# Task towers with the tower weights stationary, and each task's second unit as seven products

**Profile.** The page is one execution under the profiler, slowest core; times in us unless marked ns, Lnnn a source line. Parts: engine busy times, 40 slices in busy tenths (PEclk is TensorE's granted clock), DMA queues, the critical chain, the costliest instruction groups (busy, mean ns, idle before and its releaser), DMA issues.

```text
span 1617.8 us, 18929 instructions
## 1 busy us (share of the span) xinstructions
PE 1602.4 (99%) x7120; PEld 1326.5 (82%) x7120; DVE 1250.3 (77%) x1640; ACT 798.7 (49%) x885; POOL 1025.9 (63%) x304
## 2 busy tenths in 40 slices
PE   8999999999999999999999999999999999999999
PEld 6888888877888888888888888888888888888887
DVE  7888888988778879887787798776878769666651
ACT  6566656645555555555555565555556323222220
POOL 5678878997876978887768788766778402020000
PEclk9999999999999999999999999999999999999999
DMA  7888988787767654765676557669656795324320
GB/s 261 265 249 260 354 260 269 257 241 264 236 251 254 226 205 160 282 207 188 250 273 219 191 181 260 209 216 296 242 202 190 199 218 142 105 81 114 92 65 2
DMA packets 114716, 341.16 MB, mean 211 GB/s; under 512 B 9408, under 2 KB 77120, under 8 KB 77632
## 3 DMA queue, kind: packets, MB, share of 16 engines
q1 hardware_dynamic: 111472, 320.28, 58.8%
q0 software_dynamic: 2592, 18.88, 6.0%
q10 hardware_dynamic: 560, 0.79, 0.2%
HBM read 273.81 MB, written 71.34 MB: 213 GB/s over the span
## 4 chain that ended last, share of the span: by engine, by line
PE 91%; DVE 3%; issue 2%; POOL 1%; DMA 1%; ACT 1%; DVEq 0%; SPq 0%; ACTq 0%
PE bank_b L817 17%; PE bank_b L819 17%; PE bank_b L821 17%; PE bank_e L817 8%; PE bank_e L819 8%; PE bank_e L821 8%; PE bank_a L817 5%; PE bank_a L819 5%; PE bank_a L821 5%; DVE gated L1067 2%; DMA blocks<-gated 1%; POOL right_low L541 1%; POOL left_low L534 1%; DVE left_low L1009 0%; PE bank_b L879 0%
## 5 line engine op out<-in xcount | busy, mean ns | idle before, releaser
L541 POOL TENSOR_TENSOR right_low<-raw,right_high 128x2048 fp32r<-128x2048 f32 (+1 forms) x231 | 893.9, 3901 | 382.3 <-ACT right_high L620 382.3
L817 PE MATMUL bank_b<-right_high,left_high 128*128 128x512 f32 x1280 | 498.7, 390 | 1.7 <-ACT terms L684 1.5
L819 PE MATMUL bank_b<-right_low,left_high 128*128 128x512 f32 x1280 | 498.0, 389 | 0.0
L821 PE MATMUL bank_b<-right_high,left_low 128*128 128x512 f32 x1280 | 498.0, 389 | 0.0
L620 ACT ACTIVATE right_high<-raw 128x2048 fp32r<-128x2048 f32 (+1 forms) x237 | 399.0, 1701 | 51.8 <-PE bank_e L821 37.7
L817 PEld LDWEIGHTS bank_b<-right_high,left_high 128*128 128x128 f32 x1280 | 240.2, 188 | 52.8 <-ACT terms L684 2.4
L821 PEld LDWEIGHTS bank_b<-right_high,left_low 128*128 128x128 f32 x1280 | 240.2, 188 | 50.0
L819 PEld LDWEIGHTS bank_b<-right_low,left_high 128*128 128x128 f32 x1280 | 240.3, 188 | 49.5
L1067 DVE SCALAR_TENSOR_TENSOR gated<-bank_a,gate,gated 128x512 f32<-128x512 f32 x384 | 257.0, 742 | 3.9 <-ACT bank_a L669 3.2
L817 PE MATMUL bank_e<-right_high,left_high 128*128 128x512 f32 x640 | 249.4, 390 | 1.6 <-issue 1.2
L821 PE MATMUL bank_e<-right_high,left_low 128*128 128x512 f32 x640 | 249.0, 389 | 0.0
(11 more groups left out here) (74 smaller groups left out, 1481.9 us busy)
## 6 DMA issues: line engine op xcount, KB each, us to landing
raw<-spare SPq DMA_DIRECT2D x96, 1024.0 KB, 4.8
raw<-we SPq DMA_DIRECT2D x93, 1024.0 KB, 5.4
blocks<-gated SPq DMA_DIRECT2D x32, 1024.0 KB, 8.7
x_raw<-blocks SPq DMA_DIRECT2D x256, 128.0 KB, 2.8
spare<-x_raw SPq DMA_DIRECT2D x18, 1024.0 KB, 6.3
spare<-raw SPq DMA_DIRECT2D x11, 1024.0 KB, 6.6
raw<-wt SPq DMA_DIRECT2D x32, 256.0 KB, 6.1
raw<-we POOLq DMA_DIRECT2D x7, 1024.0 KB, 8.3
```

The costliest lines, as they stand in the source:

```text
L541: nc.gpsimd.tensor_tensor(right_low[b][:, k, :], slots[slot(m)][:, k, :], right_high[b][:, k, :].bitcast(F32), ALU.subtract).then_inc(low_ ...
L817: nc.tensor.matmul(bank[:, :], lhs_high[:, k, :], right_high[b][:, k, :], start=opens and k == 0, stop=False, skip_group_check=not opens)
L819: nc.tensor.matmul(bank[:, :], lhs_high[:, k, :], right_low[b][:, k, :], start=False, stop=False, skip_group_check=not opens)
L821: last = nc.tensor.matmul(bank[:, :], lhs_low[:, k, :], right_high[b][:, k, :], start=False, stop=k == KQ - 1, skip_group_check=not opens)
```

**Timings so far.**

| | before |
|---|---|
| time, median of 3 runs | 1621.42 us |
| profiled execution, its own time | 1619.96 us |
| its span | 1617.8 us |
| TensorE clock granted, mean | 0.999 |
| PE busy | 1602.4 us (99%), 7120 matmuls |
| VectorE (DVE) busy | 1250.3 us (77%) |
| ScalarE (ACT) busy | 798.7 us (49%) |
| GpSimd (POOL) busy | 1025.9 us (63%) |
| chain that ended last | PE 91%, DVE 3%, issue 2%, POOL 1%, DMA 1%, ACT 1% |

**Computes.**

```python
B, D, H, E, T, HT = (2048, 1024, 1024, 8, 4, 512)   # rows, in, expert out, experts, tasks, tower
expert_out = jax.nn.relu(jnp.einsum('bd,ehd->bhe', x, We))
gate = jax.nn.softmax(jnp.einsum('bd,ted->bet', x, Wg), axis=1)
gated = jnp.einsum('bhe,bet->bht', expert_out, gate)
h1 = jax.nn.relu(jnp.einsum('bht,tkh->bkt', gated, Wt1))
out = jnp.einsum('bkt,tk->bt', h1, Wt2)
```

**Modification.** The towers' operands change places. The stationary operand is now wt1, split into high and low parts in the buffers of the rows, and the moving operand is a turned 128x2048 block of `gated`, read by TensorE in a strided order. A task has two units: the first (chunks 0 and 1) is 16 block products as in the first step, the second (chunks 2 and 3) is seven block products in 14 jobs with the sums S1 to S4 of wt1 and T1 to T4 of `gated` blocks made by VectorE. The hidden units now lie along partitions, so ScalarE takes relu, VectorE adds the four hidden tiles weighted with wt2 into one 128x512 tile for each chunk, turns it and reduces it; at the end TensorE adds four groups of partitions in fp32 with columns of a unit matrix, and VectorE copies the answer before the store. GpSimd makes the low parts of the other 8 of a task's 11 moving blocks. VectorE's and ScalarE's lists are ordered anew. A task's blocks come to the chip in 1 MB loads.

```diff
+
+
+TOWER_FIRST = (OF_W12, OF_W22, OF_W11, OF_W21)
+TOWER_PLACE = {W11: FREE1, T3: FREE1, T1: FREE0, W22: FREE2, T2: OF_W12, W21: OF_W21, T4: OF_W21}
+TOWER_RIGHTS = QUARTERS + 7
...
         def low_on_dve(m):
-            if not FIRST <= m < EXPERT_RIGHTS:
+            if m >= EXPERT_RIGHTS:
+                return (m - EXPERT_RIGHTS) % TOWER_RIGHTS in (2, 3, QUARTERS + W22)
+            if m < FIRST:
                 return False
             S, j = step_of(m)
...
+                        c, kh = {W11: (2, 0), W21: (2, 1), T1: (3, 0), W22: (3, 1)}[n - QUARTERS]
+                    for i in range(TILES):
+                        sp.wait_ge(gated_out[i], gated_outs(c, 1))
                     for q in range(P // B):
-                        at = t * P + (2 * kh + q // 2) * B
-                        sp.dma_start(flat(raw[b])[q * B:(q + 1) * B, :],
-                                     wt1_rows[at:at + B, q % 2 * KQ * N:(q % 2 + 1) * KQ * N]).then_inc(raw_in[b], 16)
+                        at = t * N + q * P
+                        sp.dma_start(flat(slots[b])[q * B:(q + 1) * B, :].rearrange("r (a n) -> r a n", n=P),
+                                     blocks[c, kh, :, at:at + P].rearrange("(a r) n -> r a n", r=B)
+                                     ).then_inc(raw_in[b], 16)
                     return
                 S, j = step_of(m)
                 s = turn_of(S)
...
+            def load_wt1(t, kh):
+                for q in range(P // B):
+                    at = t * P + (2 * kh + q // 2) * B
+                    sp.dma_start(flat(x_raw[kh])[q * B:(q + 1) * B, :],
+                                 wt1_rows[at:at + B, q % 2 * KQ * N:(q % 2 + 1) * KQ * N]).then_inc(x_in[kh], 16)
...
+            def load_sums_blocks(t, j):
+                if t == 0:
+                    sp.wait_ge(gated_out[TOWER_PLACE[j] - FREE0], gated_outs(CHUNKS - 1, 1))
+                else:
+                    wait_low(sp, tower_right(t - 1, QUARTERS + {T1: T1, W22: W22, W11: T3}[j]))
+                    sp.wait_ge(tower_sums_made, tower_sum(t - 1, T2))
+                load(tower_right(t, QUARTERS + j))
...
+            for t in range(TASKS):
+                wait_low(sp, tower_right(t, 3))
+                load(tower_right(t, QUARTERS + W21))
+                if t + 1 == TASKS:
+                    continue
+                for n in (1, 2):
+                    wait_low(sp, tower_right(t, n))
+                    load(tower_right(t + 1, n))
+                wait_left_low(sp, CHUNKS + t, A22)
+                wait_left_low(sp, CHUNKS + t, S4)
+                load_wt1(t + 1, 1)
+                sp.wait_ge(sums_made, sums(CHUNKS + t, S3))
+                load_wt1(t + 1, 0)
+                load_sums_blocks(t + 1, T1)
+                wait_low(sp, tower_right(t, QUARTERS + T2))
+                sp.wait_ge(tower_sums_made, tower_sum(t, T4))
+                load(tower_right(t + 1, 0))
+                load_sums_blocks(t + 1, W22)
+                load_sums_blocks(t + 1, W11)
+                wait_low(sp, tower_right(t, QUARTERS + T4))
+                load(tower_right(t + 1, 3))
+            sp.wait_ge(answered, 2)
...
+        def unit_banks(t):
+            return {C11: bank_b[t % 2], C21: bank_a, C12: bank_e, C22: bank_b[1 - t % 2]}
...
+            def unit_relu(t, k, h):
+                o, i = OF_W21 if k in (C11, C21) else OF_W22, h if k in (C11, C12) else 2 + h
+                act.wait_ge(job_done, first_unit_job(t, o, i))
+                relu_of(unit_banks(t)[k][h])
...
+            def of_rows(tile, k, turned_rows):
+                if not turned_rows:
+                    return tile[:, k, :]
+                return tile[:, :, :].rearrange("p k n -> p (k n)").rearrange("p (a k r) -> p k a r", k=KQ, r=B)[:, k, :, :]
+
+            def product(bank, lhs_high, lhs_low, b, opens, waits=None, turned_rows=False):
+                to = bank[:, :].rearrange("p (a r) -> p a r", r=B) if turned_rows else bank[:, :]
                 for k in range(KQ):
                     if waits:
                         waits(k)
-                    nc.tensor.matmul(bank[:, :], lhs_high[:, k, :], right_high[b][:, k, :],
...
+                    high_part, low_part = (of_rows(tile[b], k, turned_rows) for tile in (right_high, right_low))
+                    nc.tensor.matmul(to, lhs_high[:, k, :], high_part,
                                      start=opens and k == 0, stop=False, skip_group_check=not opens)
-                    nc.tensor.matmul(bank[:, :], lhs_high[:, k, :], right_low[b][:, k, :],
+                    nc.tensor.matmul(to, lhs_high[:, k, :], low_part,
                                      start=False, stop=False, skip_group_check=not opens)
-                    last = nc.tensor.matmul(bank[:, :], lhs_low[:, k, :], right_high[b][:, k, :],
...
-            def tower_unit(g):
-                t, c, i = tower(g)
...
-                        wait_low(pe, m)
-                    ks = slice(kh * KQ, (kh + 1) * KQ)
-                    last = product(bank, gt_high[g % PRODUCTS][:, ks, :], gt_low[g % PRODUCTS][:, ks, :], m % RING,
-                                   kh == 0)
...
+            def tower_job(t, j, h, bank, opens_bank):
+                m = tower_right(t, QUARTERS + j)
+                rows = slice(h * P, (h + 1) * P)
+                if h == 0:
+                    wait_low(pe, m)
+                    wait_left_low(pe, CHUNKS + t, j)
+                product(bank, left_high[j][:, :, rows], left_low[j][:, :, rows], m % RING, opens_bank,
+                        turned_rows=True).then_inc(job_done, 1)
+
+            def first_unit(t):
+                S, L = unit(t, 0), CHUNKS + t
+                for o in range(QUARTERS):
+                    for i in range(TILES):
+                        k, h = ((C11, C21) if o < 2 else (C12, C22))[i // 2], i % 2
+                        j = LEFT_OF_QUARTER[o][i // 2]
+                        m = tower_right(t, o)
+                        if i == 0:
+                            wait_low(pe, m)
+                        if o < 2 and h == 0:
+                            wait_left_low(pe, L, j)
+                        if o in (OF_W11, OF_W12):
+                            if k == C11:
+                                wait_seen(pe, ALL_STEPS - 2 if t == 0 else S - 2, C21 if t == 0 else C22, h)
+                            else:
+                                wait_seen(pe, S - 1, {C21: C22, C12: C12, C22: C21}[k], h)
+                        rows = slice(h * P, (h + 1) * P)
+                        product(unit_banks(t)[k][h], left_high[left_of(j)][:, :, rows], left_low[left_of(j)][:, :, rows],
+                                m % RING, o in (OF_W11, OF_W12), turned_rows=True).then_inc(job_done, 1)
+
+            def second_unit(t):
...
+            def second_unit(t):
+                S, bank = unit(t, 1), v_bank(unit(t, 1))
+                for h in range(2):
+                    wait_seen(pe, S - 1, C11, h)
+                    tower_job(t, 0, h, bank[h], True)
+                for h in range(2):
+                    wait_seen(pe, S - 1, C21, h)
...
+                    pe.wait_ge(p1_copied, step(S, h))
+                    tower_job(t, 3, h, bank[h], False)
+                for h in range(2):
...
+                    pe.wait_ge(p5_copied, step(S, h))
+                    tower_job(t, 5, h, bank_e[h], False)
+                for h in range(2):
...
+            def fold_results():
+                pe.wait_ge(unit_made, 1)
+                pe.wait_ge(unit_reduced, TASKS * CHUNKS)
+                for q in range(P // B):
+                    for n in range(2):
+                        last = nc.tensor.matmul(bank_a[n][0:B, 0:HALF_RESULTS], unit_matrix[:, q * B:(q + 1) * B],
+                                                results[n], start=q == 0, stop=q == P // B - 1)
+                last.then_inc(folded, 1)
...
-                tower_unit(g)
+            for t in range(TASKS):
+                first_unit(t)
+                second_unit(t)
+            fold_results()
...
-            def turn(g):
-                b = g % RING
-                dve.wait_ge(gt_in[b], (g // RING + 1) * (P // B) * 16)
-                nc.vector.transpose(gt_raw[b], gt_raw[b]).then_inc(gt_turned, 1)
-
...
-            def gt_lows(g):
...
-                    dve.wait_ge(gt_high_made, g * HALVES + kh + 1)
-                    ks = slice(kh * KQ, (kh + 1) * KQ)
-                    last = nc.vector.tensor_tensor(
-                        gt_low[g % PRODUCTS][:, ks, :].rearrange(rows, i=B),
-                        gt_raw[g % RING][:, kh * N:(kh + 1) * N].rearrange("p (q k i) -> p q k i", q=P // B, i=B),
-                        gt_high[g % PRODUCTS][:, ks, :].bitcast(F32).rearrange(rows, i=B), ALU.subtract)
-                last.then_inc(gt_low_made, 1)
-
-            def head(g):
-                t, c, i = tower(g)
-                bank = tower_banks[g % 8]
-                at = c * TURNS + i * TASKS + t
```

(190 more changed lines are left out.)

240 lines of the change are left out of this document (159 added, 81 removed).

**Estimate beforehand.** The prediction took TensorE to bound the kernel throughout. From 1621.4 us it subtracted 21.7 for fewer matmuls and added 8 for waits and 4 for the end, giving 1611.7 us; it predicted 1611 us, range 1601 to 1629.

**Outcome.** The edit hardly moved the run time (+0.5%).

| | before | after |
|---|---|---|
| time, median | 1621.39 us (4 runs, 1621.1 to 1622.52) | 1630.18 us (4 runs, 1627.44 to 1632.62) |
| ratio to before | 1 | 1.005, 95% interval 1.0037 to 1.0062 |
| profiled execution, its own time | 1619.96 us | 1632.62 us |
| its span | 1617.8 us | 1630.8 us |
| granted clock, mean | 0.999 | 0.997 |

The change made the kernel 8.8 us slower by the medians.

The account below looks back on a forecast made before the run.

Parts of the forecast that it names:

- 96 matmuls less, 21.7 us: Towers: a task's 384 matmuls become 192 plus 168; at the old pace of 0.2264 us, 96 fewer save 21.7 us.
- if a moving operand read in strides streams as fast: Towers: condition on the 21.7 us saving, that TensorE's strided read keeps 0.2264 us a matmul; no cost given.
- the other side: Towers: VectorE's 128x1024 operations take 2.8 to 3.75 us, TensorE waits 36 us, about 1640 us; slower by over 0.2%: 0.18.
- TensorE kept fed but for 2 us a task, 8 us in all: Towers: VectorE has no room on average, so TensorE was expected to wait 2 us a task, adding 8 us.
- VectorE's list was priced at about 81 us a task: Towers: VectorE's turns, heads, sums, low parts and reductions make about 81 us, against 81.5 us of matmuls a task.
- VectorE against GpSimd on SBUF: Towers: with GpSimd less busy, VectorE's 128x1024 sums and low parts take 1.8 us, not 2.8 to 3.75.
- The end, 4 us more: After the last tower matmul: relu, head, turn, reduction, eight small matmuls, copy and store in sequence add about 4 us.

**Why the prediction was wrong.**

The prediction was 1611 us, 1601 to 1629, faster with a chance of 0.74; measured were 1630.18 us, slower than 1621.39.

1. **96 matmuls less, 21.7 us: right in number, but the pace did not hold, and that is the main cause of the slower kernel.** The sum kept 0.2264 us a matmul "if a moving operand read in strides streams as fast", and no row bore on it. Read as the change reads it, in 16 runs of 32 columns, it streams at 0.2367 us from start to start in place of 0.2267, and over 1440 matmuls that takes back 14.4 us. With the moving blocks read in straight order (and so on the wrong columns), the instructions else the same, the kernel took 1621.2 us, level with before (0.9997); with the same 16 runs put into the towers of the kernel before, that one took 1636.4 us against 1622.1. In both runs the form in which the 512 neighbouring PSUM columns are written changed along with the read, so which of the two views costs the 0.0100 us is open. The condition was named and given no price, and the one sentence for the other side was spent on VectorE.

   The Trainium skill, page "SBUF — State Buffer", section "Door 1: The DMA port swizzle", says that accesses which stay in a 16-byte line run at full bandwidth and each crossing to a new line costs. A run of 32 fp32 columns is eight full lines, so by that rule this read would cost what the straight one does. The measured 0.0100 us a matmul differs, and the measurement decides; read in 8 runs of 64 columns a matmul took 0.2267 us, as the rule has it.

2. **TensorE kept fed but for 2 us a task, 8 us in all: the total nearly, by luck, the place wrong.** It lost 11.3 us, all in the first 65 us of the towers and none in the three later tasks. VectorE's list was priced at about 81 us a task; in the 85 us that the second and the third task each took it was 77.8 and 76.4 us busy, and TensorE never waited. The average hid that the first task's second unit has two more turns ahead of it and sits right behind the last expert step, with VectorE busy for 48.4 of the 50 us from 1300. There TensorE waited 7.1 us for the low part of one block (W21), which VectorE turned late and GpSimd finished late. Cutting the two extra turns to 32 of their 2048 columns brought the change from 1630.2 to 1625.3 us.

3. **VectorE against GpSimd on SBUF: the mechanism right, the size put on the wrong instructions.** The sums and low parts of 128x1024, put at 1.8 us, took 1.44. The block sums of 128x2048, put at 2.7, took 3.8 to 4.4 us where a low part of GpSimd ran beside them and 2.25 to 2.3 us elsewhere, and the low part took up to 6.8 us in place of 4.75. With GpSimd's low parts of the first task cut to 32 of each 512 columns, on top of the straight read, the sum took 2.35 us and the kernel 1613.2 us against 1621.2. The Trainium skill, page "SBUF — State Buffer", section "SBUF: two separate sides", describes one port pair that these two engines take in turns for a whole instruction, which a VectorE operation on two SBUF inputs needs against a GpSimd operation that reads SBUF; the trace agrees: GpSimd's first half of W21's low part took 2.36 us, as alone, the sum that began 0.12 us behind it took 4.39 us, and GpSimd's second half took 4.4 us.

4. **The clock was left out of the sum.** Behind the 7 us wait the granted clock was 0.50 for 4.6 us (the 1.2 GHz level), and matmuls started 0.43 us apart, about 2 us lost. A stall can cost more than its length.

5. **The end, 4 us more: measured 6.3.** The 16 recorded fp32 matmuls that fold the partitions took 3.5 us from 1624.9, and two copies and a store came behind; before, VectorE's one reduction and the store had followed the last matmul, 2.8 us in all.

6. **The way to the other side** that the prediction named (VectorE's 128x1024 operations at 2.8 to 3.75 us, 1640 us) did not happen. The kernel got slower by another, the pace of the matmuls above all: -21.8 + 14.4 + 11.3 + 6.3 = +10.2 us, besides scatter of some us in the expert steps. Without the 14.4 us this sum is -4.2 us; with the read set straight TensorE's lost time grew by 4.4 us, and the kernel was level with before.

**What to carry to other kernels.**

When a change alters how TensorE reads its moving operand, price the pace of a matmul as a term of its own: 4% on each of 1440 matmuls took back two thirds of what was saved, and no idle time shows it, only the count of records in a window. Where two engines contend for SBUF, judge the most crowded stretch and not the average, and expect that a thing moved earlier in a full list can start a rival earlier too: with one block turned sooner the kernel took 1639.2 us in place of 1630.2. If the order of data for TensorE can be made while another engine copies them anyway, that is the first thing to try next; it was not tried here.

**What the runs showed of the hardware that was not expected.**

- A moving operand in 16 runs of 32 fp32r columns: 0.2367 us a matmul; in 8 runs of 64, or straight: 0.2267 us. The 0.2367 us were the same with wt1 or `gated` as the moving operand, and with VectorE 62% or 91% busy. At the 1.2 GHz level the difference is gone: 0.43 us in 16 runs and 0.43 us in straight order. (The view of the written bank changed with the read; the two were not tried apart.)
- The lower clock came behind every pause of about 7 us between starts. Behind short ones it was not settled by their length: with the blocks read straight it came behind 2.36 us (nine matmuls up to 0.43 us apart), and with GpSimd's low parts cut as well it did not behind the same 2.36 us; with W21 turned earlier it came behind 2.13 us, and in the change it did not behind 2.13 us, nor with the two turns cut behind 2.72 us. The Trainium skill, page "TensorE: Matmul & The Clock Gate", section "What's actually happening", says that the array's default is the throttled clock and activity releases it; the traces agree.
- GpSimd's pieces of 128x64, some 0.3 us each when alone (two in 0.59 us), took 2.65 us for two when they began beside a sum of VectorE.
